# Scan input in PSUM, B and C repeated by DMA, GpSimd's product tied to VectorE's next multiply, skip and gate on VectorE in PSUM

## The chip, the cores and the metric

One core of one Trainium2 chip runs the whole program. The metric is the device time of one execution in microseconds, the median of the runs shown.

## What is computed

The program is an audio tower: a patch embedding, one attention block, one mixture of experts, four state-space (Mamba) layers, and a second mixture of experts. The change touches the state-space layers (and one constant that the embedding stage used to load for them). Of the reference only this matters:

```python
xz = jnp.einsum('bld,ed->ble', u, p['in_proj_w'])
x, z = jnp.split(xz, 2, axis=-1)
...
x = sum((p['conv_w'][:, k] * xp[:, k:k + L, :] for k in range(D_CONV))) + p['conv_b']
x = jax.nn.silu(x)
x_dbl = jnp.einsum('bld,ed->ble', x, p['x_proj_w'])
dt, Bm, Cm = jnp.split(x_dbl, [DT_RANK, DT_RANK + D_STATE], axis=-1)
dt = jax.nn.softplus(jnp.einsum('blr,dr->bld', dt, p['dt_proj_w']) + p['dt_proj_b'])
A = -jnp.exp(p['A_log'])
def step(h, xs):
    dA = jnp.exp(dt_t[:, :, None] * A)
    h = dA * h + (dt_t * x_t)[:, :, None] * B_t[:, None, :]
    y = jnp.einsum('bds,bs->bd', h, C_t)
...
y = ys.transpose(1, 0, 2) + x * p['D_skip']
y = y * jax.nn.silu(z)
return jnp.einsum('bld,ed->ble', y, p['out_proj_w'])
```

There are 64 sequences of 23 tokens (1472 tokens), 192 model channels, 384 inner channels, 16 states (`DS`) and 4 layers. All of it is in f32.

## The kernel before

The 384 inner channels lie as 3 groups (`DT3`) of 128 partitions. The tokens go through in 4 chunks per layer of 368 tokens (`CT`), so the stage has 16 chunks, numbered `n`. Within a chunk the work goes state by state: 16 states `s`, each with

- `decay` = exp(dt * a) on ScalarE: three instructions of 128x352, up to 4 states ahead (`DEEP`);
- `state_in` = dt_x * B on VectorE (the function `feed`, one instruction of 128x1104). B comes out of PSUM: TensorE has spread one row of B over 128 partitions there with a selection matrix (`spread_b`);
- `states`, the recurrence itself, one VectorE scan of 128x1104 over `decay` and `state_in`;
- `c_states` = states * C on GpSimd, 128x1104 ("the product" below). C was spread over the partitions by TensorE (`spread_c`) and copied to SBUF by ScalarE (`c_repeated`);
- the sum over the states on TensorE: three identity matmuls per state that accumulate in PSUM banks 0 to 2 (`reduce`, 3 states behind, `LAG`). Each appears as two rows of MATMUL, so six per state.

The front end of the next chunk (norm, input projection, convolution, x projection, dt) is cut in pieces and put between the states by the hand-written table `AT`: a piece with the number 7 stands, on each of its engines, behind state 7 of the current chunk. Each engine has its own program in this order and synchronises by semaphores. The pieces named later are: `centre` (0), `eps` (2) and `scale` (5) of the norm, `convolve` (7, 8, 9: three taps each), the `silus` (10) on ScalarE, `project_x` (11) on TensorE, `low_rank` (10) on ScalarE, `split_bc` (10) on VectorE (B and C as three bf16 parts, for exact spreading), `soften` (12) on ScalarE, `finish_dt` (14) on VectorE, and of the chunk before `add_skip` (2) on VectorE, the `gate` on GpSimd (5), `project_out` (14) on TensorE and `add_mixed` (15) on VectorE. B and C of a chunk come out of `project_x`; `split_bc` waits for it:

```python
def split_bc(n, c):
    dve.wait_ge(x_summed, n + 1)
```

VectorE runs `feed` of the next state ahead of the scan of this one; the product waits for its scan:

```python
if s + 1 < DS:
    feed(n, c, s + 1)
...
dve.tensor_tensor_scan(hs[:, s % DEEP], ...
...
pool.wait_ge(scanned, i + 1)
pool.wait_ge(c_stored, i + 1)
```

## Time and profile before

| | us |
|---|---|
| median of 3 runs | 2528.8 (2526.3 to 2532.45) |
| the profiled execution's own time | 2531.89 |
| its span, first to last instruction | 2530.1 |
| state-space stage: first `feed`, last skip | 731.0, 2220.4 of the span |
| VectorE busy | 1741.8 |
| TensorE busy | 1793.7 |
| GpSimd busy | 967.2 |
| ScalarE busy | 951.1 |

The page gives busy time over the whole span, in which four other stages lie. Within the state-space stage the question is which engine never gets to rest, and, since a VectorE instruction's duration includes the time in which it stands still once issued, whether equal instructions take equal times. So the timeline and the groups by shape say more than the busy shares.

### The profile page before, as it was taken

To read this page: it belongs to the slowest core of one execution; us is meant where nothing else is said; L and a number is where in the kernel's file an instruction comes from. 1 tells how busy PE (TensorE), PEld (TensorE's weight loads), DVE (VectorE), ACT (ScalarE), POOL (GpSimd) and SP (SyncE) were. 2 spreads that over 40 slices of the span, in tenths; PEclk is the share of its full clock that TensorE was granted. 3 is DMA by queue.
4 is the path that set the end of the run, shared out by engine and by line. 5 is a ranking of instruction groups with operands and counts; after the bars stand their busy time and mean duration, and the time that the engine had idled before them with its cause. 6 is when DMAs were issued, how large, how long until landed. Compare 5 with 4: busy or idle time off the path is not lost. (4 is left out here: it accounts for less than half of the span.)

```text
span 2530.1 us, 23877 instructions
## 1 busy us (share of the span) xinstructions
PE 1793.7 (71%) x7388; PEld 1136.7 (45%) x7388; DVE 1741.8 (69%) x1739; ACT 951.1 (38%) x1953; POOL 967.2 (38%) x463
## 2 busy tenths in 40 slices
PE   7988882888367766766766766767667666673993
PEld 3566772455233433433433433333333333352993
DVE  3155532111469998998998998998998998932442
ACT  0132232111145445444544544544544535321331
POOL 3122213000414544544554554554554554813003
PEclk9898875889578888888988988988988978875997
DMA  9100001232200000000000000000000000033112
GB/s 216 59 1 0 0 0 44 71 90 60 65 0 1 1 0 12 0 0 5 2 0 11 0 0 7 1 0 11 1 0 5 1 0 0 0 75 126 37 41 68
DMA packets 34635, 64.08 MB, mean 25 GB/s; under 512 B 6988, under 2 KB 28512, under 8 KB 33304
## 3 DMA queue, kind: packets, MB, share of 16 engines
q1 hardware_dynamic: 27875, 50.93, 7.6%
q0 software_dynamic: 6656, 11.91, 1.6%
q8 instruction: 48, 0.79, 0.1%
q14 instruction: 56, 0.46, 0.1%
HBM read 45.59 MB, written 17.20 MB: 25 GB/s over the span
## 5 line engine op out<-in xcount | busy, mean ns | idle before, releaser
L1772 POOL TENSOR_TENSOR c_states<-states,c_repeated 128x1104 f32<-128x1104 f32 x256 | 701.1, 2742 | 760.0 <-DVE states L1735 740.9
L1735 DVE TENSOR_TENSOR_SCAN states<-decay,state_in 128x1104 f32<-128x1104 f32 x256 | 812.0, 3172 | 8.5 <-issue 8.5
L1502 PE MATMUL banks<-c_states,const_ident 128*128 128x368 f32 x1536 | 636.6, 559 | 158.2 <-DVE y L1704 83.2
L1502 PEld LDWEIGHTS banks<-c_states,const_ident 128*128 128x128 f32 x1536 | 335.5, 226 | 351.8 <-DVE y L1704 89.1
L1621 ACT ACTIVATE decay<-dt,a_neg 128x352 f32<-128x352 f32 x768 | 393.3, 576 | 106.8 <-DVE dt L1677 106.0
L1721 DVE TENSOR_TENSOR state_in<-dt_x,banks 128x1104 f32<-128x1104 f32 x256 | 329.2, 1286 | 16.1 <-PE banks L1490 13.0
L1627 ACT ACTIVATE c_repeated<-banks 128x368 f32<-128x368 f32 x256 | 119.9, 468 | 304.6 <-PE banks L1495 304.0
L1429 PE MATMUL banks<-ss_un,layer_in 96*128 96x368 f32 x384 | 152.6, 540 | 76.3 <-DVE conv_sum L1649 44.3
L967 DVE TENSOR_TENSOR moe_expert_hidden<-moe_gate_silu,banks 128x460 f32<-128x460 f32 x32 | 20.3, 633 | 202.9 <-ACT moe_gate_silu L949 202.9
L1429 PEld LDWEIGHTS banks<-ss_un,layer_in 96*128 96x128 f32 x384 | 77.8, 213 | 148.9 <-DVE conv_sum L1649 65.6
L1495 PE MATMUL banks<-bc_parts,const_spread 96*128 96x368 bf16 x256 | 91.1, 356 | 65.9 <-ACT c_repeated L1627 65.9
L923 PE MATMUL banks<-moe_slot_inputs,moe_expert_in 96*128 96x460 f32 x256 | 119.1, 626 | 18.1 <-issue 14.7
L106 PE MATMUL banks<-resid,const_mean 96*96 96x368 f32 x64 | 42.4, 815 | 123.3 <-DVE resid L1710 121.0
L1181 POOL DMA_INDIRECT combine_gathered<-results,moe_gather_rows x48 | 46.2, 963 | 183.6 <-PEq L1158 160.2
L1490 PE MATMUL banks<-bc_parts,const_spread 96*128 96x368 bf16 x256 | 90.8, 356 | 23.7 <-DVE state_in L1721 19.7
L295 PE MATMUL banks<-patches,patch_w 96*96 96x368 f32 x256 | 81.9, 484 | 17.4 <-DVE patches L270 17.4
L1078 PE MATMUL banks<-moe_slot_inputs,moe_tile_in 96*128 96x128 f32 x720 | 87.9, 280 | 1.2 <-ACT moe_slot_inputs L1095 1.2
L1495 PEld LDWEIGHTS banks<-bc_parts,const_spread 96*128 96x128 bf16 x256 | 27.3, 107 | 136.4 <-ACT c_repeated L1627 90.2
L923 PEld LDWEIGHTS banks<-moe_slot_inputs,moe_expert_in 96*128 96x128 f32 x256 | 54.9, 219 | 74.3 <-issue 73.2
L1078 PEld LDWEIGHTS banks<-moe_slot_inputs,moe_tile_in 96*128 96x128 f32 x720 | 86.7, 196 | 1.9 <-ACT moe_slot_inputs L1095 1.9
L1649 DVE SCALAR_TENSOR_TENSOR conv_sum<-banks,layer_conv,conv_sum 128x352 f32<-128x352 f32 x144 | 80.4, 559 | 10.2 <-ACT conv_sum L1553 6.8
L978 POOL DMA_DIRECT2D results<-moe_expert_results x8 | 10.1, 1268 | 196.4 <-DVE moe_expert_results L959 196.4
(248 smaller groups left out, 2498.0 us busy)
## 6 DMA issues: line engine op xcount, KB each, us to landing
signal<-in_x SPq DMA_DIRECT2D x4, 2109.4 KB, 16.4
moe_expert_in<-in_moe_in SPq DMA_DIRECT2D x8, 768.0 KB, 7.5
moe_all_in<-in_moe_in SPq DMA_DIRECT2D x1, 4608.0 KB, 24.3
moe_all_out<-in_moe_out SPq DMA_DIRECT2D x1, 4608.0 KB, 35.8
moe_expert_out<-in_moe_out SPq DMA_DIRECT2D x8, 384.0 KB, 9.1
slots<-zeros SPq DMA_DIRECT2D x1, 2880.0 KB
moe_slot_rows<-slots SPq DMA_DIRECT2D x30, 96.0 KB, 1.9
results<-moe_tile_results SPq DMA_DIRECT2D x30, 96.0 KB, 1.6
```

Of the source, the lines that this page charges most:

```text
L295: mm = pe.matmul(banks[k][0:DH, 0:CT], w[:, p, k * DH:(k + 1) * DH], patches[c % 2][:, p].rearrange("c b t -> c (b t)"), start=(p == 0), s ...
L923: mm = pe.matmul(banks[2 * (n % 2) + part][:, 0:CAP], wi[e % 2][:, k, o:o + 128], xt[e % 2][:, k], start=(k == 0), stop=(k == 1))
L1078: mm = pe.matmul(banks[2 * u + h // FIRST][:, h % FIRST * TS:(h % FIRST + 1) * TS], wi[u][:, k, h * 128:(h + 1) * 128], xt[u][:, k], start ...
L1429: mm = pe.matmul(banks[6 + m % 2][:, 0:CT], in_w[:, k, m * 128:(m + 1) * 128], un[:, k], start=(k == 0), stop=(k == 1))
L1490: pe.matmul(banks[3 + s % 2][:, 0:CT], consts["spread"][:, s], bc[:, c % 2], start=True, stop=True).then_inc(b_spread, 1)
L1495: pe.matmul(banks[5][:, 0:CT], consts["spread"][:, DS + s], bc[:, c % 2], start=True, stop=True).then_inc(c_spread, 1)
L1502: mm = pe.matmul(banks[d][:, 0:CT], consts["ident"][:], prod[:, s % DEEP, d * CT:(d + 1) * CT], start=(s == 0), stop=(s == DS - 1))
L1621: last = act.activation(da[:, s % DEEP, d, :, 1:], dt[:, c % 2, d].rearrange("p (b t) -> p b t", t=T)[:, :, 1:], ACT.Exp, scale=a_neg[:, d ...
L1627: act.activation(cs[:, s % DEEP], banks[5][:, 0:CT], ACT.Copy).then_inc(c_stored, 1)
L1721: dve.tensor_tensor(dbx[:, s % DEEP].rearrange("p (d t) -> p d t", d=DT3), dtx[:, c % 2], banks[3 + s % 2][:, 0:CT].unsqueeze(1).broadcast ...
L1735: dve.tensor_tensor_scan(hs[:, s % DEEP], da[:, s % DEEP].rearrange("p d b t -> p (d b t)"), dbx[:, s % DEEP], 0.0, ALU.mult, ALU.add).the ...
L1772: pool.tensor_tensor(prod[:, s % DEEP].rearrange("p (d t) -> p d t", d=DT3), hs[:, s % DEEP].rearrange("p (d t) -> p d t", d=DT3), cs[:, s ...
```

## The change

- B and C are no longer spread by TensorE. ScalarE stores the x projection whole (`store_x`, 44 rows), one DMA writes its first 32 rows to HBM, and eight DMAs per chunk (four quarters of four states, for B and for C) read them back repeated over the 128 partitions, into `b_repeated` and `c_repeated` (128x16x368 each). `split_bc`, `store_mid`, both spreads and ScalarE's copy of C go. The queue of SyncE gets a program written out chunk by chunk.
- `feed` reads two SBUF operands (dt_x and B) and writes PSUM banks 3 to 5; the scan reads `decay` from SBUF and its input from PSUM. There is one such input, so `feed` of state s+1 comes behind the scan of state s, and the scan behind its own `feed`.
- GpSimd's product of state s waits until VectorE has done `feed` of state s+1 (not just for its own scan). `states` has two buffers, not four.
- Skip and gate both run on VectorE, in PSUM, behind state 1 (before: skip behind state 2, gate on GpSimd behind state 5). The first `reduce` of a chunk waits for the gate of the chunk before.

```diff
@@ AT
-    "low rank": 10, "store mid": 13, "soften": 12,
-    "centre": 0, "eps": 2, "scale": 5, "convolve": (7, 8, 9), "split": 10, "finish": 14, "mixed": 15, "skip": 2,
-    "gate": 5,
+    "store x": 10, "soften": 12,
+    "centre": 0, "eps": 2, "scale": 5, "convolve": (7, 8, 9), "finish": 14, "mixed": 15, "skip": 1,
@@ tiles
-        dbx = sb("state_in", [128, DEEP, DT3 * CT])
-        hs = sb("states", [128, DEEP, DT3 * CT])
-        cs = sb("c_repeated", [128, DEEP, CT])
+        fed_in = psum[:, 3:6].rearrange("p b c -> p (b c)")[:, 0:DT3 * CT]
+        hs = sb("states", [128, 2, DT3 * CT])
@@ SyncE
+            def repeat_states(n, c, q):
+                if not is_first(n):
+                    sp.wait_ge(fed, DS * (n - 1) + QS * (q + 1))
+                    sp.wait_ge(produced, DS * (n - 1) + QS * (q + 1))
+                states = slice(QS * q, QS * (q + 1))
+                for tile, first, landed in ((bt, 0, b_landed[q]), (ct, DS, c_landed[q])):
+                    rows = bc_rows[c % 2, first + QS * q:first + QS * (q + 1)]
+                    sp.dma_start(tile[:, states], rows.unsqueeze(0).broadcast_to([128, QS, CT])).then_inc(landed, 16)
+
+            def chunk_loads(n, l, c):
+                sp.wait_ge(xd_stored, n + 1)
+                sp.dma_start(bc_rows[c % 2], xd[0:2 * DS]).then_inc(bc_written, 16)
+                sp.wait_ge(bc_written, 16 * n + 16)
+                for q in range(NQ):
+                    if c == 1 and q == NQ - 1:
+                        sp.wait_ge(added, n)
+                        sp.dma_start(out_p[:], params_out[l]).then_inc(out_landed, 16)
+                    repeat_states(n, c, q)
...
@@ TensorE
             def reduce(n, s):
-                if s == 0:
-                    pe.wait_ge(skipped, DT3 * n + 1)
+                if s == 0 and not is_first(n):
+                    pe.wait_ge(gated, n)
...
-                    if s + LEAD < DS:
-                        spread_b(n, c, s + LEAD)
-                    elif not is_last(n):
-                        spread_b(n + 1, c + 1, s + LEAD - DS)
-                    spread_c(n, c, s)
@@ ScalarE
+            def store_x(n):
                 act.wait_ge(x_summed, n + 1)
                 act.wait_ge(dt_summed, DT3 * n + 1)
...
+                act.activation(xd[:], banks[6][0:XD, 0:CT], ACT.Copy).then_inc(xd_stored, 1)
@@ VectorE
+            def add_skip_and_gate(n, l, c):
                 dve.wait_ge(reduced, DS * (n + 1) + 1)
                 dve.wait_ge(out_landed, 16 * l + 16)
+                for d in range(DT3):
+                    dve.scalar_tensor_tensor(banks[d][:, 0:CT], xa[:, c % 2, d], skip[:, d:d + 1], banks[d][:, 0:CT],
+                                             ALU.mult, ALU.add).then_inc(skipped, 1)
                 dve.wait_ge(out_summed, n + 1)
+                dve.wait_ge(z_silued, DT3 * (n + 1))
...
+                    dve.wait_ge(skipped, DT3 * n + d + 2)
+                    last = dve.tensor_tensor(yg[:, d], banks[d][:, 0:CT], zs[:, c % 2, d], ALU.mult)
...
             def feed(n, c, s):
                 i = DS * n + s
-                dve.wait_ge(b_spread, i + 1)
+                dve.wait_ge(b_landed[s // QS], 16 * n + 16)
                 if s == 0:
                     dve.wait_ge(dtx_ready, n + 1)
-                if not (is_first(n) and s < DEEP):
-                    dve.wait_ge(scanned, i - DEEP + 1)
-                dve.tensor_tensor(dbx[:, s % DEEP].rearrange("p (d t) -> p d t", d=DT3), dtx[:, c % 2],
-                                  banks[3 + s % 2][:, 0:CT].unsqueeze(1).broadcast_to([128, DT3, CT]), ALU.mult).then_inc(fed, 1)
+                if not (is_first(n) and s == 0):
+                    dve.wait_ge(scanned, i)
+                dve.tensor_tensor(fed_in.rearrange("p (d t) -> p d t", d=DT3), dtx[:, c % 2],
+                                  bt[:, s].unsqueeze(1).broadcast_to([128, DT3, CT]), ALU.mult).then_inc(fed, 1)
@@ GpSimd
-                    pool.wait_ge(scanned, i + 1)
-                    pool.wait_ge(c_stored, i + 1)
+                    if is_last(n) and s == DS - 1:
+                        pool.wait_ge(scanned, i + 1)
+                    else:
+                        pool.wait_ge(fed, i + 2)
+                    pool.wait_ge(c_landed[s // QS], 16 * n + 16)
```

How the rows move on the engines is seen at three places. The first is VectorE in the loop body, behind states 1 and 2 of a chunk. In these listings the scan is printed as SCALAR_TENSOR_TENSOR, and L1721 (before) and L1684 (after) are `feed`; the bracket names the semaphores waited for (a semaphore that shares its number with one of an earlier stage is printed by that one's name). Before:

```order
L1720 REGISTER_ALU [waits b_spread]
L1721 TENSOR_TENSOR state_in<-dt_x,banks 128x1104 [waits scanned]
L1735 SCALAR_TENSOR_TENSOR states<-decay,state_in 128x1104 [waits c_states_ready,decay_ready,state_in_ready]
L1716 REGISTER_ALU
L1721 TENSOR_TENSOR state_in<-dt_x,banks 128x1104 [waits scanned,b_spread]
L1735 SCALAR_TENSOR_TENSOR states<-decay,state_in 128x1104 [waits c_states_ready,decay_ready,state_in_ready]
L136 TENSOR_SCALAR ss_var_eps<-banks 92x4 [waits patch_b_landed]
L1704 SCALAR_TENSOR_TENSOR y<-conv_silu,layer_out,banks 128x368 [waits mixer_summed,patches_padded,c_states_summed]
L1704 SCALAR_TENSOR_TENSOR y<-conv_silu,layer_out,banks 128x368 x2
```

And of the changed kernel:

```order
L1684 TENSOR_TENSOR banks<-dt_x,b_repeated 128x1104 [waits scanned,exps_turned_done]
L1691 REGISTER_ALU
L1695 SCALAR_TENSOR_TENSOR states<-decay,banks 128x1104 [waits c_states_ready,decay_ready,state_in_ready]
L1659 ISA [waits c_states_summed]
L1661 SCALAR_TENSOR_TENSOR banks<-conv_silu,layer_out,banks 128x368 [waits patches_sorted]
L1661 SCALAR_TENSOR_TENSOR banks<-conv_silu,layer_out,banks 128x368 x2
L1664 REGISTER_ALU [waits mixer_summed]
L1666 ISA [waits scores_masked]
L1667 TENSOR_TENSOR y<-banks,gate_silu_z 128x368 [waits y_skip_ready]
```

The skip has moved one state up, the gate follows it, and each scan now waits for the `feed` in the row ahead of it, which itself reads two SBUF tiles.

The second is GpSimd's products in the first chunk, before:

```order
L1757 MEMSET dt_low_rank 96x368 [waits exps_stored]
L1772 TENSOR_TENSOR c_states<-states,c_repeated 128x1104 [waits c_stored,scanned,exps_stored]
L1772 TENSOR_TENSOR c_states<-states,c_repeated 128x1104 [waits c_stored,scanned] x3
L1772 TENSOR_TENSOR c_states<-states,c_repeated 128x1104 [waits c_states_summed,c_stored,scanned] x12
L1381 UNCONDITIONAL_BRANCH
```

and of the changed kernel:

```order
L1714 MEMSET layer_dt_w 44x384
L1726 TENSOR_TENSOR c_states<-states,c_repeated 128x1104 [waits context_normed,state_in_ready] x4
L1726 TENSOR_TENSOR c_states<-states,c_repeated 128x1104 [waits c_states_summed,context_turned_done,state_in_ready] x4
L1726 TENSOR_TENSOR c_states<-states,c_repeated 128x1104 [waits c_states_summed,context_stored,state_in_ready] x4
L1726 TENSOR_TENSOR c_states<-states,c_repeated 128x1104 [waits c_states_summed,out_summed,state_in_ready] x4
```

The wait is now on `state_in_ready` (VectorE's multiply of the next state) and on the quarter of C, whose four semaphores carry old names here.

The third is ScalarE in the first chunk, from its state 10 on, where the chunk's dt is made (L1585 and L1587 are its exp and log). Before:

```order
L1570 ACTIVATE dt_low_rank<-banks 12x368
L1621 ACTIVATE decay<-dt,a_neg 128x16x22 x3
L1627 ACTIVATE c_repeated<-banks 128x368
L1621 ACTIVATE decay<-dt,a_neg 128x16x22 x3
L1627 ACTIVATE c_repeated<-banks 128x368
L1582 ACTIVATE dt_in<-banks,layer_conv 128x368
```

and of the changed kernel:

```order
L1555 ACTIVATE x_projected<-banks 44x368
L1600 ACTIVATE decay<-dt,a_neg 128x16x22 x6
L1563 ACTIVATE dt_in<-banks,layer_conv 128x368
L1564 ACTIVATE dt_exp<-banks,layer_conv 128x368
L1563 ACTIVATE dt_in<-banks,layer_conv 128x368
L1564 ACTIVATE dt_exp<-banks,layer_conv 128x368
```

The copies of C are gone; `decay` of state 11 still stands behind the store of the x projection, and `decay` of state 13 behind the exp and log of dt.

## Rows read from the trace of the kernel before

**Rows 1.** Busy us in the state-space stage: PE, PEld, DVE, ACT, POOL; clock; DMA.

```profile
731.00:2215.00 1484.00, 1028.65 (x3169) 560.93 (x3169) 1387.84 (x902) 712.94 (x1385) 766.87 (x270) 0.84 0.01 3
```

**Rows 2.** Group of the small squares on TensorE, in the same stretch.

```profile
L113 PE MATMUL banks<-const_mean,ss_sq 96*92 96x1 f32 x240 | 23.8, 229 | 10.5 <-ACT ss_sq L132 10.5
```

**Rows 3.** Groups of VectorE, equal shapes together: count, busy, mean ns, idle before.

```profile
L1735 DVE TENSOR_TENSOR_SCAN states<-decay,state_in 128x1104 f32<-128x1104 f32 x256 | 812.0, 3172 | 8.5 <-issue 8.5
L1721 DVE TENSOR_TENSOR state_in<-dt_x,banks 128x1104 f32<-128x1104 f32 x256 | 329.2, 1286 | 16.1 <-PE banks L1490 13.0 <-DVE dt_x L1680 2.3
...
L1649 DVE SCALAR_TENSOR_TENSOR conv_sum<-banks,layer_conv,conv_sum 128x336 f32<-128x336 f32 x48 | 27.3, 568 | 1.7
...
L1710 DVE TENSOR_TENSOR resid<-resid,banks 96x368 f32<-96x368 f32 x32 | 15.3, 517 | 8.0 <-PE banks L1481 8.0
L148 DVE TENSOR_TENSOR ss_xn<-ss_xc,banks 96x736 f32<-96x736 f32 x16 | 14.2, 888 | 2.2 <-PE banks L121 2.2
...
L1670 DVE TENSOR_SCALAR dt_rounding<-dt_exp 128x1104 f32<-128x1104 f32 x16 | 11.3, 706 | 3.6 <-ACT dt_exp L1585 3.6
```

**Rows 4.** Timeline of VectorE: start us, duration us.

```profile
1129.04 1.27 DVE L1721 TENSOR_TENSOR state_in<-dt_x,banks 128x1104 f32<-128x1104 f32 x1
1130.23 3.81 DVE L1735 TENSOR_TENSOR_SCAN states<-decay,state_in 128x1104 f32<-128x1104 f32 x1
```

**Rows 5.** Timeline of GpSimd, the same states.

```profile
1129.19 2.53 POOL L1772 TENSOR_TENSOR c_states<-states,c_repeated 128x1104 f32<-128x1104 f32 x1 [2.39 <-DVE states L1735]
1134.12 2.53 POOL L1772 TENSOR_TENSOR c_states<-states,c_repeated 128x1104 f32<-128x1104 f32 x1 [2.40 <-DVE states L1735]
```

**Rows 6.** Lines L1721 and L1735: duration ns min/median/max of all.

```profile
L1721 DVE TENSOR_TENSOR state_in<-dt_x,banks x256: 1270/1287/1305, 731.0 to 2204.1; 128x1104 f32<-128x1104 f32 x128
...
L1735 DVE TENSOR_TENSOR_SCAN states<-decay,state_in x256: 2441/2974/4699, 733.5 to 2208.7; 128x1104 f32<-128x1104 f32 x128
```

**Rows 7.** Line L1680, once per chunk: first and last start us.

```profile
L1680 DVE TENSOR_TENSOR dt_x<-dt,conv_silu x16: 1307/1307/1310, 729.6 to 2132.1; 128x1104 f32<-128x1104 f32 x16
```

**Rows 8.** Timeline of VectorE, two of the dt steps.

```profile
1187.45 3.51 DVE L1672 TENSOR_TENSOR dt_rounding<-dt_exp,dt_rounding 128x1104 f32<-128x1104 f32 x1
1190.99 1.31 DVE L1674 TENSOR_TENSOR dt_rounding<-dt_in,dt_rounding 128x1104 f32<-128x1104 f32 x1
```

**Rows 9.** Timeline of TensorE behind the last tap of a chunk.

```profile
1157.67 3.85 PE L1429 MATMUL banks<-ss_un,layer_in 96*128 96x368 f32 x8 [1.57 <-DVE conv_sum L1649]
...
1161.93 2.34 PE L1502 MATMUL banks<-c_states,const_ident 128*128 128x368 f32 x6
1164.20 2.05 PE L1436 MATMUL banks<-conv_silu,layer_conv 128*44 128x368 f32 x6
```

**Rows 10.** Timeline of ScalarE, the same chunk, states 10 to 13.

```profile
1166.29 0.47 ACT L1570 ACTIVATE dt_low_rank<-banks 12x368 f32<-12x368 f32 x1 [1.94 <-PE banks L1436]
1166.78 1.54 ACT L1621 ACTIVATE decay<-dt,a_neg 128x352 f32<-128x352 f32 x3
...
1177.58 1.53 ACT L1621 ACTIVATE decay<-dt,a_neg 128x352 f32<-128x352 f32 x3
```

**Rows 11.** Waits of VectorE in the stage: total us, times, longest.

```profile
DVE bc_parts L1659 <- PE banks L1436: 64.2, 15, 5.1
```

**Rows 12.** Timeline of TensorE at the start of a chunk.

```profile
1199.87 2.74 PE L106 MATMUL banks<-resid,const_mean 96*96 96x368 f32 x4 [8.41 <-DVE resid L1710]
```

**Rows 13.** DMA issues: count, KB each, us to landing.

```profile
moe_expert_in<-in_moe_in SPq DMA_DIRECT2D x8, 768.0 KB, 7.5
...
moe_expert_out<-in_moe_out SPq DMA_DIRECT2D x8, 384.0 KB, 9.1
```

**Rows 14.** Timeline of VectorE at the end of the stage.

```profile
2213.36 0.95 DVE L1710 TENSOR_TENSOR resid<-resid,banks 96x368 f32<-96x368 f32 x2
2220.43 1.61 DVE L1704 SCALAR_TENSOR_TENSOR y<-conv_silu,layer_out,banks 128x368 f32<-128x368 f32 x3 [6.12 <-PE banks L1502]
```

More of the change, by code:

```diff
@@ L279, in _ @@
             pool.wait_ge(zeroed, 1)
-            pool.wait_ge(const_landed, 16 * len(const_srcs))
-            pool.tensor_copy(consts["spread"][:], part_rows[:].unsqueeze(2).broadcast_to([6 * DS, 2 * DS, 128])).then_inc(spread_made, 1)
         @block.tensor
@@ L1318, in state_space @@
         zs = sb("gate_silu_z", [128, 2, DT3, CT])
-        dtr = sb("dt_low_rank", [DH, CT])
-        rest = sb("bc_rest", [2 * DS, CT])
-        mid = sb("bc_mid", [2 * DS, CT], BF16)
-        bc = sb("bc_parts", [3 * 2 * DS, 2, CT], BF16)
+        xd = sb("x_projected", [XD, CT])
+        QS = 4
+        NQ = DS // QS
+        bt = sb("b_repeated", [128, DS, CT])
+        ct = sb("c_repeated", [128, DS, CT])
         xb = sb("dt_in", [128, DT3, CT])
@@ L1349, in state_space @@
         x_summed = sem("x_proj_summed")
-        dtr_stored = sem("dt_low_rank_stored")
-        bc_step = sem("bc_step")
-        bc_mid_stored = sem("bc_mid_stored")
+        xd_stored = sem("x_projected_stored")
+        bc_written = sem("bc_rows_written")
+        b_landed = [sem(f"b_states{q}_landed") for q in range(NQ)]
+        c_landed = [sem(f"c_states{q}_landed") for q in range(NQ)]
         low_rank_zeroed = sem("low_rank_zeroed")
@@ new lines, in chunk_loads @@
+            def chunk_loads(n, l, c):
[7 more added lines that the diff above has]
+                    repeat_states(n, c, q)
+                if c == NC - 1 and not is_last(n):
+                    sp.wait_ge(dt_stored, DT3 * (n + 1) + 1)
+                    sp.dma_start(in_p[:], params_in[l + 1]).then_inc(in_landed, 16)
+                    sp.dma_start(conv_p[:], params_conv[l + 1]).then_inc(in_landed, 16)
+                    sp.dma_start(dtw[2 * DS:XD, :], dt_w[l + 1]).then_inc(in_landed, 16)
@@ L1416, in _ @@
+            for n in range(NC * LAYERS):
+                chunk_loads(n, n // NC, n % NC)
         @block.tensor
@@ L1523, in _ @@
                 start(0, 0, 0, s)
-            for s in range(LEAD):
-                spread_b(0, 0, s)
             all_chunks(pe, states)
@@ L1600, in start @@
                     silus(n, c)
-                if s == AT["low rank"]:
-                    low_rank(n)
-                if s == AT["store mid"]:
-                    store_mid(n, c)
+                if s == AT["store x"]:
+                    store_x(n)
                 if s == AT["soften"]:
@@ L1726, in states @@
                     i = DS * n + s
-                    if s + 1 < DS:
-                        feed(n, c, s + 1)
-                    elif not is_last(n):
-                        feed(n + 1, c + 1, 0)
+                    feed(n, c, s)
                     dve.wait_ge(fed, i + 1)
                     dve.wait_ge(decayed, i + 1)
-                    if not (is_first(n) and s < DEEP):
-                        dve.wait_ge(produced, i - DEEP + 1)
-                    dve.tensor_tensor_scan(hs[:, s % DEEP], da[:, s % DEEP].rearrange("p d b t -> p (d b t)"), dbx[:, s % DEEP], 0.0,
+                    if not (is_first(n) and s < 2):
+                        dve.wait_ge(produced, i - 1)
+                    dve.tensor_tensor_scan(hs[:, s % 2], da[:, s % DEEP].rearrange("p d b t -> p (d b t)"), fed_in, 0.0,
                                            ALU.mult, ALU.add).then_inc(scanned, 1)
@@ L1746, in _ @@
                 start(0, 0, s)
-            feed(0, 0, 0)
             all_chunks(dve, states)
             last = NC * LAYERS - 1
-            add_skip(last, LAYERS - 1, NC - 1)
+            add_skip_and_gate(last, LAYERS - 1, NC - 1)
             add_mixed(last, NC - 1)
@@ L1772, in states @@
                     pool.tensor_tensor(prod[:, s % DEEP].rearrange("p (d t) -> p d t", d=DT3),
-                                       hs[:, s % DEEP].rearrange("p (d t) -> p d t", d=DT3),
-                                       cs[:, s % DEEP].unsqueeze(1).broadcast_to([128, DT3, CT]), ALU.mult).then_inc(produced, 1)
-                    if s == AT["gate"] and not is_first(n):
-                        gate(n - 1, (c - 1) % NC)
+                                       hs[:, s % 2].rearrange("p (d t) -> p d t", d=DT3),
+                                       ct[:, s].unsqueeze(1).broadcast_to([128, DT3, CT]), ALU.mult).then_inc(produced, 1)
             all_chunks(pool, states)
-            gate(NC * LAYERS - 1, NC - 1)
 def normalise_tokens(nc, tag, banks, consts, src, dst):
@@ L1868, in audio_tower @@
         consts = {name: sb("const_" + name, shape, dt) for name, (shape, dt) in CONSTS.items()}
-        consts["spread"] = sb("const_spread", [6 * DS, 2 * DS, 128], BF16)
         def show(tile):
@@ L1881, in audio_tower @@
         slots0, results0 = dram("slots0", E * CAP + 2 * N), dram("results0", E * CAP)
+        bc_rows = nc.dram_tensor("bc_rows", (2, 2 * DS, CT), F32, kind="Internal").ap()
         slots1, results1 = dram("slots1", NT * TS), dram("results1", NT * TS)
-        embed(nc, banks, stream, a["x"], a["tok_w"], a["tok_b"], consts, {name: a[name] for name in (*CONSTS, "part_rows")},
+        embed(nc, banks, stream, a["x"], a["tok_w"], a["tok_b"], consts, {name: a[name] for name in CONSTS},
               (slots0[0:E * CAP], slots1))
```

94 lines of the change are left out of this document (16 added, 78 removed).

## The prediction

> **What bounds the kernel now.** I read the stage's busy times first: VectorE is busy 1388 of 1484 us, TensorE 1029, GpSimd 767, ScalarE 713, with a mean granted clock of 0.84 [rows 1]. So VectorE is the candidate. Next its groups and the spread of single lines: part of its busy time is standing still, for the scan takes 3.17 us on average [rows 3] and 2.44 at best, 4.70 at worst, while `feed`, equally wide, takes 1.27 to 1.31 every time [rows 6].
>
> The timeline says where the scan's spread comes from. One product runs from 1129.19 to 1131.72; the scan beside it is issued at 1130.23 and ends at 1134.04; the next product starts at 1134.12 [rows 4, 5]. That scan takes 3.81 us, and 2.32 of them lie behind the product's end. The product begins 0.08 behind the scan's end. So scan and product never overlap: the product reads two SBUF tiles, the scan too, and whichever comes second stands until the first is through. `feed`, which has one SBUF and one PSUM input, lies inside the first product at its normal 1.27 us. The same collision is seen in the dt steps: L1672, two SBUF inputs, takes 3.51 beside a product, L1674, of the same kind, 1.31 without one [rows 8]. A state therefore costs scan + product = 1134.12 - 1129.19 = 4.93 us. Around the 16 states of a chunk come the front end's pieces and one long wait: `split_bc` waits 64.2/15 = 4.3 us a chunk for the x projection [rows 11]. From the first to the last `dt_x` there are 15 chunk periods: (2132.1 - 729.6)/15 = **93.5 us** [rows 7].
>
> **What a state costs afterwards.** The scan has one SBUF input and, by what `feed` shows, does not collide; `feed` now has two and does. The product is tied to the end of the next `feed`, so that it lies beside a scan. Count from the end F of a `feed`: the product runs from F+0.08 to F+2.61 [rows 5]. The scan waits for its `feed`; steps of VectorE that depend on each other follow at 0.03 to 0.04 (1187.45 + 3.51 to 1190.99) [rows 8], where independent ones overlap by 0.08 (1129.04 + 1.27 to 1130.23) [rows 4]. An undisturbed scan takes 2.45 [rows 6], and ends at F+2.49. The next `feed` is issued at F+2.53 and would end at F+3.84; the product holds it until F+2.61, but an instruction already issued needs less from there (the scan 2.32 for 2.44 [rows 4, 6]), 1.19 for 1.31: F+3.80. So VectorE's own chain decides, **3.84 us** per state for 4.93, with little to spare.
>
> What the trace does not show is VectorE writing PSUM, and a scan reading it. Nearest rows: `feed` with one PSUM input 1.29 [rows 3], the same with both in SBUF 1.31 [rows 8]. Lower bound: 0.02 less on each, 256 x 0.04 = 10 us less; upper: each pays its fixed part twice. The 368 wide L1710 takes 0.52 [rows 3], the 1104 wide steps 1.31, which leaves 0.12 fixed: 256 x 0.24 = 61 us more. I take no difference, since the one pair there is shows none.
>
> A rule speaks against this. The Trainium skill, "VectorE: DVE Perf Modes", section on the TRN2 errata, gives 120 cycles of fixed cost for a PSUM source and 58 for SBUF. By that each scan would pay 62 cycles, 0.065 us, more: 17 us over 256. The two rows above do not bear it out, so the sum goes without.
>
> **The rest of VectorE's chunk.** centre and scale 2 x 0.89, nine taps 9 x 0.57 and gaps 5.2, mixed 2 x 0.52 [rows 3]; skip 1.6 for three [rows 14]; gate, three multiplies like L1710, 1.6; dt steps 0.7 [rows 3] + 4 x 1.31 [rows 8] and gaps 6.1 (all with no product beside them, since the product of state 14 waits for the `feed` behind them). Sum 17.3. The four steps of `split_bc` go. Before, most of these pieces lay beside a product, and cost nothing extra; now each adds its length. With 16 x 3.84 = 61.4 that is 78.7.
>
> **Where VectorE will stand.** (1) The last tap of a chunk frees TensorE for the z projections, a reduce, and the x projection: 1157.67 to 1166.25, then ScalarE stores at 1166.29 [rows 9, 10]: 8.6 us. The two spreads in it (the gap in front of 1161.93, 0.6) go: 8.0. ScalarE then needs the store, 0.5, and `decay` of state 11, 1.5, which stands behind it in its program: 10.1 us. VectorE has in that time `feed` and scan 10 and `feed` 11, 5.1. So the wait moves from `split_bc` to scan 11: **5.0 us**. At full clock throughout the TensorE part would be some 1.2 shorter; at the low clock (0.67 a matmul of this width, 2.74 for 4 [rows 12]) 4.8 longer. (2) From `decay` 11 to `decay` 13 ScalarE took 10.8 us (1166.78 to 1177.58) [rows 10], with two copies of C that go, 0.9; `decay` 13 ends some 9 us behind the end of `decay` 11, when VectorE, 3.84 x 2 on, is at scan 13: 0.9 to 2.2, I take **1.5**. (3) The skip now stands behind state 1, and waits for the last reduce of the chunk before. TensorE must first do mean 2.7, at the low clock after 8.4 idle [rows 12], a reduce 2.3 [rows 9], the 16 small squares 23.8/15 = 1.6 [rows 2], which wait for centre and ScalarE's square (two steps of 0.9 behind the first scan, 5.6 into the chunk), and the last reduce 2.3: 9.5 to 9.6. VectorE arrives at 8.6 (two states and centre). **1.0**, and about 4.5 if the clock stays low.
>
> Chunk: 78.7 + 7.5 = 86.2; the first has no skip, gate and mixed, which takes 0.3 off the mean: **85.9**. Gain 15 x 7.6 = 114.
>
> Behind the last `dt_x`: before, 2133.4 to 2213.4, 80.0 [rows 7, 14]. After, one state and mixed 4.9, 16 states 61.4, skip, gate and wait 4.0: 70.3. Gain 9.7. Then last scan to skip 7.0 [rows 14] becomes product 2.6 and reduce 2.3: gain 2.1; and the gate takes 1.6 on VectorE where on GpSimd it is as wide as a product, 2.5: 0.9. Together 12.7.
>
> **Costed at nothing.** The DMAs: per chunk 47 KB out and 8 x 736 KB back. 768 KB take 7.5 us [rows 13], so 60 us of 86 even one behind the other. The first quarter is asked for behind the store, some 28 us before `feed` 0 needs it; the last when the product of state 15 is done, 4 us into the chunk, and is needed at state 12. If this cover is gone, each us late is a us per chunk. SyncE's queue also carries the layer weights behind the last quarter of chunk 3, to be there at state 6, 25 us on. What ScalarE and TensorE are spared per state is work that VectorE did not wait for.
>
> **Sum.** 2531.9 - 114 - 12.7 = 2405; the profiled execution stands 3 above the median, so I say **2405**.
>
> **Rivals.**
> - As above, mechanism and sizes (57%): 2370 to 2440. Its lower end is stalls (1) and (2) at their small values, 15 x 1.8 = 27 less, and 10 of PSUM.
> - The state costs more than 3.84 (20%): `feed` must pay its whole 1.31 behind the product, 2.61 + 1.31 = 3.92 (+20), or PSUM costs up to +61: 2425 to 2470. For it: product and scan end within 0.12 of each other. Against: the scan's 2.32 behind a release.
> - TensorE's clock sinks where the spreads no longer fill its gaps (12%): (1) +4.8, (3) +3.5, 8.3 x 15 = 125 at most: 2440 to 2530. For it: it is at the low level after 8.4 idle. Against: a state keeps about the same share of TensorE's time, the reduce of 3.84 us where it was reduce and two spreads of 4.93.
> - Faster still (6%): the waits shrink, as VectorE's later front end hides them: below 2370.
> - Slower than before (5%): the repeated rows. 384 KB took 9.1 us once [rows 13]; at 17.5 us for 736 KB the eight take 140 us per chunk, and the stage is bound by them: 2530 + 16 x 46 = 3270. It decides from 93.5/8 = 11.7 us each.
> That the change does not do what it says would show as scans of 3.2 us again, at about 2530; I give it under 1%.
>
> A measurement tells apart about 0.2%, 5 us. Range 2365 to 2475: it leaves out the DMA case, most of the low clock case, and the tails. Chances: faster 0.93, same 0.01, slower 0.06.
>
> **What would show it.** Right: scans all 2.45, `feed` 1.3 to 1.4, products at 3.84 spacing; a wait of VectorE for `decay` of about 5 us once a chunk; a `dt_x` period of 86. Wrong: `feed` over 1.5 (collision), VectorE waiting for a landing of B, MATMULs of 0.67 in the reduces.

## The result and the profile after

The changed kernel takes **2350.1 us** (median of 4 runs, 2342.8 to 2354.5) against 2528.7: a ratio of 0.929, with a 95% interval of 0.926 to 0.932. It is faster by 178.6 us, where 124 were forecast, and the time lies 15 us below the range. The profiled execution took 2347.0 with a span of 2345.3.

The stage's busy times, in the columns of [rows 1]:

```profile
728.00:2030.00 1302.00, 908.06 (x2655) 480.79 (x2655) 1192.80 (x884) 596.22 (x1114) 639.75 (x254) 0.89 0.20 75
```

From the first multiply to the last are 1302 us (727.9 to 2029.9), where there were 1473 [rows 6]. VectorE is still the engine that hardly rests: it is busy for 1193 of 1302 us. TensorE has 908, GpSimd 640, ScalarE 596, and the granted clock is 0.89.

The groups of VectorE that answer to [rows 3], and the spread of the two main lines, which answers to [rows 6]:

```profile
L1695 DVE TENSOR_TENSOR_SCAN states<-decay,banks 128x1104 f32<-128x1104 f32 x256 | 628.1, 2453 | 72.9 <-ACT decay L1600 64.0
L1684 DVE TENSOR_TENSOR banks<-dt_x,b_repeated 128x1104 f32<-128x1104 f32 x256 | 336.0, 1312 | 15.8 <-DVE states L1695 2.8
...
L1661 DVE SCALAR_TENSOR_TENSOR banks<-conv_silu,layer_out,banks 128x368 f32<-128x368 f32 x48 | 25.9, 602 | 19.3 <-PE banks L1494 19.3
...
L1667 DVE TENSOR_TENSOR y<-banks,gate_silu_z 128x368 f32<-128x368 f32 x48 | 22.9, 533 | 0.0
```

```profile
L1684 DVE TENSOR_TENSOR banks<-dt_x,b_repeated x256: 1303/1317/1319, 727.9 to 2029.9; 128x1104 f32<-128x1104 f32 x128
...
L1695 DVE TENSOR_TENSOR_SCAN states<-decay,banks x256: 2453/2453/2455, 729.3 to 2031.3; 128x1104 f32<-128x1104 f32 x128
```

The scan is down from 3.17 us to 2.45 every single time. The multiply (`feed`) now has two SBUF inputs and writes PSUM, and takes 1.31, never above 1.32. So neither is ever held up by a product.

VectorE and GpSimd over two states, as [rows 4, 5]:

```profile
1238.36 0.13 DVE L135 TENSOR_SCALAR ss_var_eps<-banks 92x4 f32<-92x4 f32 x1
1238.55 1.32 DVE L1684 TENSOR_TENSOR banks<-dt_x,b_repeated 128x1104 f32<-128x1104 f32 x1
1239.90 2.45 DVE L1695 TENSOR_TENSOR_SCAN states<-decay,banks 128x1104 f32<-128x1104 f32 x1
1242.46 1.32 DVE L1684 TENSOR_TENSOR banks<-dt_x,b_repeated 128x1104 f32<-128x1104 f32 x1
```

```profile
1239.94 2.52 POOL L1726 TENSOR_TENSOR c_states<-states,c_repeated 128x1104 f32<-128x1104 f32 x1 [1.31 <-DVE banks L1684]
1243.93 2.51 POOL L1726 TENSOR_TENSOR c_states<-states,c_repeated 128x1104 f32<-128x1104 f32 x1 [1.47 <-DVE banks L1684]
```

A state is 1242.46 - 1238.55 = 3.91 us where it was 4.93 [rows 5]. The products start 0.04 and 0.12 behind the starts of the scans (1239.90 and 1243.81) and lie beside them. Between the end of a scan and the multiply that depends on it are 0.11 us (1239.90 + 2.45 to 1242.46), between a multiply and its scan 0.03. The small eps step, 0.13 us at 1238.36, starts before its scan's end and costs nothing: from the multiply at 1234.65 (given with the waits below) to the one at 1238.55 are also 3.90 us.

The chunk period, as [rows 7], is (1962.8 - 726.5)/15 = **82.4 us** for 93.5:

```profile
L1640 DVE TENSOR_TENSOR dt_x<-dt,conv_silu x16: 1307/1307/1309, 726.5 to 1962.8; 128x1104 f32<-128x1104 f32 x16
```

And what VectorE waits for in the stage (total us, times, longest), as [rows 11]:

```profile
DVE states L1695 <- ACT decay L1600: 64.0, 27, 4.6
DVE banks L1661 <- PE banks L1494: 19.3, 15, 3.9
```

The wait in front of the splitting is gone, as the splitting is. Its place is taken by a wait in front of scans, for `decay`: 64.0/15 = 4.3 us a chunk. The skip waits 15.4/15 = 1.0 us a chunk (3.9 of the 19.3 lie at the end of the stage).

In states 1 and 2, 7 and 8, and 11 to 13 of one chunk VectorE reads so:

```profile
1226.96 1.30 DVE L1684 TENSOR_TENSOR banks<-dt_x,b_repeated 128x1104 f32<-128x1104 f32 x1
1228.30 2.45 DVE L1695 TENSOR_TENSOR_SCAN states<-decay,banks 128x1104 f32<-128x1104 f32 x1
1231.77 1.62 DVE L1661 SCALAR_TENSOR_TENSOR banks<-conv_silu,layer_out,banks 128x368 f32<-128x368 f32 x3 [1.02 <-PE banks L1494]
1233.30 1.43 DVE L1667 TENSOR_TENSOR y<-banks,gate_silu_z 128x368 f32<-128x368 f32 x3
1234.65 1.31 DVE L1684 TENSOR_TENSOR banks<-dt_x,b_repeated 128x1104 f32<-128x1104 f32 x1
...
1254.80 1.32 DVE L1684 TENSOR_TENSOR banks<-dt_x,b_repeated 128x1104 f32<-128x1104 f32 x1
1256.15 2.45 DVE L1695 TENSOR_TENSOR_SCAN states<-decay,banks 128x1104 f32<-128x1104 f32 x1
1258.52 1.75 DVE L1624 SCALAR_TENSOR_TENSOR conv_sum<-banks,layer_conv,conv_sum 128x352 f32<-128x352 f32 x3
1260.18 1.31 DVE L1684 TENSOR_TENSOR banks<-dt_x,b_repeated 128x1104 f32<-128x1104 f32 x1
...
1274.84 1.32 DVE L1684 TENSOR_TENSOR banks<-dt_x,b_repeated 128x1104 f32<-128x1104 f32 x1
1280.75 2.45 DVE L1695 TENSOR_TENSOR_SCAN states<-decay,banks 128x1104 f32<-128x1104 f32 x1 [4.59 <-ACT decay L1600]
...
1288.83 2.45 DVE L1695 TENSOR_TENSOR_SCAN states<-decay,banks 128x1104 f32<-128x1104 f32 x1 [0.30 <-ACT decay L1600]
```

From the multiply at 1226.96 to that at 1234.65 are 7.69 us: a state of 3.91, the wait of 1.02 and 2.76 for skip and gate together. From 1254.80 to 1260.18 are 5.38: a state and 1.47 for taps that last 1.75. Scan 11 waits 4.59 us, scan 13 0.30.

### The profile page after: what moved, and what is told of

Its sections match the earlier page's. It is cut to its first block and busy times, and to the rows that moved or that the text cites. A ratio compares the mean times of both kernels' runs of the same rounds, so it can differ in the third digit from the quotient of the medians.

```text
span 2345.3 us, 22287 instructions
## 1 busy us (share of the span) xinstructions
PE 1670.0 (71%) x6876; PEld 1054.3 (45%) x6876; DVE 1551.1 (66%) x1723; ACT 833.6 (36%) x1681; POOL 831.2 (35%) x445
## 3 DMA queue, kind: packets, MB, share of 16 engines
q1 hardware_dynamic: 46963, 148.15, 19.4%
## 5 line engine op out<-in xcount | busy, mean ns | idle before, releaser
L1726 POOL TENSOR_TENSOR c_states<-states,c_repeated 128x1104 f32<-128x1104 f32 x256 | 644.7, 2519 | 706.7 <-DVE banks L1684 701.9
L1494 PE MATMUL banks<-c_states,const_ident 128*128 128x368 f32 x1536 | 599.4, 531 | 211.6 <-POOL c_states L1726 162.5
L1695 DVE TENSOR_TENSOR_SCAN states<-decay,banks 128x1104 f32<-128x1104 f32 x256 | 628.1, 2453 | 72.9 <-ACT decay L1600 64.0
L1494 PEld LDWEIGHTS banks<-c_states,const_ident 128*128 128x128 f32 x1536 | 309.1, 211 | 480.6 <-POOL c_states L1726 239.5
L1600 ACT ACTIVATE decay<-dt,a_neg 128x352 f32<-128x352 f32 x768 | 381.2, 575 | 161.3 <-DVE dt L1637 129.0
L1684 DVE TENSOR_TENSOR banks<-dt_x,b_repeated 128x1104 f32<-128x1104 f32 x256 | 336.0, 1312 | 15.8 <-DVE states L1695 2.8
L917 PE MATMUL banks<-moe_slot_inputs,moe_expert_in 96*128 96x460 f32 x256 | 117.1, 617 | 19.4 <-issue 16.5
L1097 ACT ACTIVATE moe_tile_hidden<-banks,moe_tile_b_in 128x128 f32<-128x128 f32 x180 | 49.8, 374 | 87.8 <-PE banks L1072 87.8
L105 PEld LDWEIGHTS banks<-resid,const_mean 96*96 96x96 f32 x64 | 15.5, 270 | 133.2 <-issue 111.0
L943 ACT ACTIVATE moe_gate_silu<-banks 128x460 f32<-128x460 f32 x32 | 17.7, 553 | 151.0 <-PE banks L917 151.0
L289 PEld LDWEIGHTS banks<-patches,patch_w 96*96 96x96 f32 x256 | 42.8, 168 | 56.2 <-DVE patches L267 17.4
```

The source lines that it names most:

```text
L105: mm = pe.matmul(self.mean_bank[0:DH, 0:CT], self.consts["mean"][:, 0:DH], src[:, k], start=(k == 0), stop=(k == 1))
L289: mm = pe.matmul(banks[k][0:DH, 0:CT], w[:, p, k * DH:(k + 1) * DH], patches[c % 2][:, p].rearrange("c b t -> c (b t)"), start=(p == 0), s ...
L917: mm = pe.matmul(banks[2 * (n % 2) + part][:, 0:CAP], wi[e % 2][:, k, o:o + 128], xt[e % 2][:, k], start=(k == 0), stop=(k == 1))
L1494: mm = pe.matmul(banks[d][:, 0:CT], consts["ident"][:], prod[:, s % DEEP, d * CT:(d + 1) * CT], start=(s == 0), stop=(s == DS - 1))
L1600: last = act.activation(da[:, s % DEEP, d, :, 1:], dt[:, c % 2, d].rearrange("p (b t) -> p b t", t=T)[:, :, 1:], ACT.Exp, scale=a_neg[:, d ...
L1684: dve.tensor_tensor(fed_in.rearrange("p (d t) -> p d t", d=DT3), dtx[:, c % 2], bt[:, s].unsqueeze(1).broadcast_to([128, DT3, CT]), ALU.mu ...
```

## The experiments

All of them compute the whole reference, except that E9 has idle memsets added. The kernel before ran beside each: 2527.5 in the runs of E1 to E4, 2528.8 in those of E5 to E8, 2526.0 in those of E9 and E10.

### E1: the product waits for its own scan

```diff
-                    if is_last(n) and s == DS - 1:
-                        pool.wait_ge(scanned, i + 1)
-                    else:
-                        pool.wait_ge(fed, i + 2)
+                    pool.wait_ge(scanned, i + 1)
```

> The changed kernel, except that GpSimd's product of a state again waits for its own scan and not for VectorE's multiply of the next state. Theory A (the tie is what keeps product and multiply apart): the product is released 0.08 us behind the scan's end, the multiply starts 0.11 behind it, so the product comes first and the multiply stands for about 2.5 us in the states with nothing between. A state becomes 2.45 + 0.08 + 2.53 + 1.2 = 6.3 us for 3.91; pieces between states hide some of it: 2350 + about 500 = 2850, multiplies (L1684) near 3.7 us in the median. Theory B (the tie does nothing, the gain is the scan's single SBUF input and the lighter TensorE and ScalarE): 2350, multiplies stay at 1.3.

Measured 2741.5 (2739.2 to 2743.3), ratio 1.085 (1.083 to 1.088). VectorE and GpSimd in a state with nothing between, and in one with taps:

```profile
1299.18 2.45 DVE L1695 TENSOR_TENSOR_SCAN states<-decay,banks 128x1104 f32<-128x1104 f32 x1
1301.74 3.67 DVE L1684 TENSOR_TENSOR banks<-dt_x,b_repeated 128x1104 f32<-128x1104 f32 x1
1305.44 2.45 DVE L1695 TENSOR_TENSOR_SCAN states<-decay,banks 128x1104 f32<-128x1104 f32 x1
...
1309.48 2.18 DVE L1684 TENSOR_TENSOR banks<-dt_x,b_repeated 128x1104 f32<-128x1104 f32 x1
```

```profile
1301.71 2.52 POOL L1723 TENSOR_TENSOR c_states<-states,c_repeated 128x1104 f32<-128x1104 f32 x1 [3.74 <-DVE states L1695]
```

The product, released 0.08 behind the scan, starts 0.03 before the multiply, which then takes 3.67: it ends 1.18 behind the product. From scan to scan a state without a piece is 6.26 us. With taps between, the multiply is still held for 0.9 (2.18 for 1.31). Over all states:

```profile
L1684 DVE TENSOR_TENSOR banks<-dt_x,b_repeated 128x1104 f32<-128x1104 f32 x256 | 747.0, 2918 | 15.7 <-DVE states L1695 2.8
```

Theory A; the 2850 were too much, since the pieces between states hide more than I counted: the state with taps takes no longer than the one without, 6.25 from scan to scan (1305.44 to 1311.69, the next scan). So with the rest of the change in place the tie is worth 391 us, and without it that rest is a loss of 8.5%.

### E2: the scan's input in SBUF

```diff
-        fed_in = psum[:, 3:6].rearrange("p b c -> p (b c)")[:, 0:DT3 * CT]
+        fed_in = sb("state_in", [128, DT3 * CT])[:]
```

> The changed kernel, except that the single buffer of the scan's input lies in SBUF and not in PSUM. Theory A (the scan collides with a product as soon as it has two SBUF inputs, and does not with one): scan, product and multiply all exclude each other, a state is about 2.4 + 2.5 + 1.3 = 6.2 us: 2850 to 2950, whichever of scan and product is first. Theory B (PSUM matters only by its access time): the scan gets 0.01 us shorter, the multiply as much: about 2345.

Measured 2732.6 (2727.6 to 2734.3), ratio 1.082 (1.079 to 1.085). GpSimd's product is released at the same moment as the scan. In most states it comes second: its mean is 4.47 us. The group, and one case:

```profile
L1726 POOL TENSOR_TENSOR c_states<-states,c_repeated 128x1104 f32<-128x1104 f32 x249 | 1111.9, 4465 | 543.3 <-DVE state_in L1684 543.3
```

```profile
1314.44 4.73 POOL L1726 TENSOR_TENSOR c_states<-states,c_repeated 128x1104 f32<-128x1104 f32 x1 [1.24 <-DVE state_in L1684]
```

```profile
1314.40 2.46 DVE L1695 TENSOR_TENSOR_SCAN states<-decay,state_in 128x1104 f32<-128x1104 f32 x1
1317.33 3.01 DVE L1684 TENSOR_TENSOR state_in<-dt_x,b_repeated 128x1104 f32<-128x1104 f32 x1 [0.47 <-DVE states L1695]
```

The product takes 4.73 us, for 2.2 of which it is held by the scan. The multiply is held by the product in turn: 3.01 at 1317.33, which ends 1.17 behind the product. The scan itself takes 2.46 from SBUF where nothing holds it, 2.45 from PSUM: PSUM's access time has no part in this. Theory A, though its 2850 to 2950 were too much, as in E1. By the Trainium skill, "SBUF — State Buffer", section "Who interferes with whom", a VectorE instruction with two SBUF inputs contends with a GpSimd instruction that reads SBUF, and one with at most one, outside the modes that use two ports, does not. The runs agree for the scan: 2.45 us in all 256 cases with one SBUF input, and products of 4.73 behind it with two.

### E8: the repeats, with the old order of VectorE and GpSimd

The scan's input in SBUF in two buffers, the multiply one state ahead, the product tied to its own scan. Skip and gate stay on VectorE, and `states` keeps its two buffers:

```diff
-        fed_in = psum[:, 3:6].rearrange("p b c -> p (b c)")[:, 0:DT3 * CT]
+        dbx = sb("state_in", [128, 2, DT3 * CT])
...
-                    feed(n, c, s)
+                    if s + 1 < DS:
+                        feed(n, c, s + 1)
+                    elif not is_last(n):
+                        feed(n + 1, c + 1, 0)
```

> The DMA repeats (and skip and gate on VectorE) alone: the scan's input in SBUF in two buffers, the multiply one state ahead of the scan and the product tied to its own scan, as in the kernel before. Theory A (a multiply with both inputs in SBUF collides too, so it no longer hides beside the product): a state is scan + product + multiply, 2.33 + 2.45 + 1.2 = 6.0 us for 4.93: 2700 to 2750, slower than before. Theory B (taking the spreads and the splitting off TensorE, ScalarE and VectorE is itself the gain): below 2528.

Measured 2721.4 (2717.1 to 2727.6), ratio 1.077 (1.075 to 1.079). The multiply, which was 1.29 whatever GpSimd did when B came out of PSUM, is now held by the product:

```profile
1315.73 3.65 DVE L1684 TENSOR_TENSOR state_in<-dt_x,b_repeated 128x1104 f32<-128x1104 f32 x1
```

Theory A. Taking the spreads and the splitting away gives nothing by itself; it turns a multiply that hid beside the product into one that does not. With the repeats in place, PSUM and tie are a gain only together: without the tie 2741.5, without PSUM 2732.6, without both 2721.4. PSUM without the repeats has no run. In the kernel before, a multiply that reads B from PSUM and a scan that reads its input from PSUM would each have one SBUF input; but the scan's input takes banks 3 to 5, and there the spreads of B and C lay.

### E5: the gate back on GpSimd

```diff
+                    if s == 5 and not is_first(n):
+                        gate(n - 1, (c - 1) % NC)
```

with the skip written to SBUF (`yg`), and the first reduce waiting for the skip, as before the change.

> The changed kernel with the gate back on GpSimd behind the product of state 5, the skip into SBUF as before but still behind state 1; one part undone. Theory A (a two-input GpSimd instruction that is not tied to a scan collides with the multiply): VectorE is spared 1.35 us a chunk, but the gate follows a product and so meets a multiply, which stands about 2.5 us: net 1 us a chunk worse, 2350 + 15 = 2365. Theory B (moving the gate is what brought the gain beyond the forecast): 2350 + 40 or more. Theory C (the gate finds room beside the scan): 2330.

Measured 2380.2 (2377.7 to 2384.7): 30 us more than the changed kernel, between A's 15 and B's 40.

```profile
L1690 DVE TENSOR_TENSOR_SCAN states<-decay,banks 128x1104 f32<-128x1104 f32 x256 | 628.0, 2453 | 91.6 <-ACT decay L1600 82.8
L1679 DVE TENSOR_TENSOR banks<-dt_x,b_repeated 128x1104 f32<-128x1104 f32 x256 | 371.3, 1450 | 13.7
```

The multiplies are 371.3 us in sum for 336.0, one collision of 2.2 us a chunk; VectorE is spared the gate's 22.9 (L1667 above); its waits for `decay` rise from 64.0 to 82.8. The collision is as expected. The longer waits for `decay` were not in the expectation, and why they grow was not looked into. The move of the gate is thus worth 30 us to the change. It is not where the miss of the forecast lies, but for 0.4 us a chunk: the prediction had put skip and gate on VectorE at 3.2, and they cost 2.76.

### E7: every repeat twice

```diff
+                    sp.dma_start(spare[:], rows.unsqueeze(0).broadcast_to([128, QS, CT])).then_inc(spare_landed, 16)
```

> The changed kernel, each repeating DMA issued a second time into a spare tile, twelve MB a chunk for six. Theory A (the repeats are hidden and their landing of 5 to 7 us leaves room; landing alone counts, not traffic beside the engines): 2350 to 2360. Theory B (the repeats are near their limit, or traffic into SBUF slows the engines): VectorE waits for landings, 16 x 5.5 = 88 us a chunk for 82: 2430 or more, or multiplies and scans longer than 1.31 and 2.45.

Measured 2355.7 (2354.0 to 2359.6). Landing times of the changed kernel, as [rows 13], and the one wait in the stage that came with the doubling:

```profile
b_repeated<-bc_rows SPq DMA_DIRECT2D x64, 736.0 KB, 5.1
c_repeated<-bc_rows SPq DMA_DIRECT2D x64, 736.0 KB, 6.6
```

```profile
DVE banks L1690 <- issue: 1.9, 1, 1.9
```

A repeat of 736 KB lands in 5.1 to 6.6 us, below the 7.5 taken from [rows 13]. With twice the bytes VectorE's multiply waits once, 1.9 us, in the whole stage; the profile names no releaser, so that it was a landing is likely and not shown. The scan stays at 2.45 and the multiply at 1.31. The chunk period is 82.6 for 82.4, and the 5.6 us more in the whole time are hardly clear of the spread. Theory A: the repeats bear the double.

### E3: decay ahead of the silus and of the dt steps

```diff
+        AHEAD = {10: (10, 11, 12), 11: (13,), 12: (14,), 13: (), 14: ()}
...
+                    for ahead in AHEAD.get(s, (s,)):
+                        decay(ahead)
```

> The changed kernel, except that ScalarE makes decay of states 11 and 12 ahead of the silus of slot 10, and those of 13 and 14 ahead of the dt steps of slot 12. Theory A (the 4.3 us a chunk that VectorE waits for decay is a matter of ScalarE's order alone): the wait goes, 64 us in all: about 2290, and no wait in its place above 1 us a chunk. Theory B (the chain over TensorE and the dt steps is what is late): the wait turns up in front of the dt steps at slot 14, and the time stays above 2330.

Measured 2280.6 (2277.8 to 2286.8), ratio 0.903 (0.900 to 0.905): 70 us less than the changed kernel. The chunk period is 78.2 for 82.4, 63 us over 15 chunks, as much as the 64.0 of the waits. VectorE's scans have no wait for ScalarE left, and no other takes their place (the skip's waits are 19.4 in all, where they were 19.3):

```profile
L1700 DVE TENSOR_TENSOR_SCAN states<-decay,banks 128x1104 f32<-128x1104 f32 x256 | 628.0, 2453 | 9.8
```

Theory A. The chain over TensorE was not late for the dt steps, only ScalarE's order made it late for the scan.

### E10: the same order in the kernel before

> The kernel before, with only ScalarE's order changed as in the better kernel (decay of states 11 to 14 ahead). Theory A (before, VectorE's wait stood in front of the splitting, on the x projection itself, so ScalarE's order is not what is late; only the short waits for decay of state 13 go): 2520 to 2529. Theory B (the order is worth its 70 us in either kernel): 2460.

Measured 2526.2 (10 runs, 2520.4 to 2531.1) against 2526.0, ratio 0.9997 (0.998 to 1.002).

```profile
DVE bc_parts L1666 <- PE banks L1437: 64.3, 15, 7.2
```

VectorE waits for the x projection as long as before the edit, and the chunk period is 93.5 as before. Theory A: that wait came with the splitting, and the reordering was worth nothing until the change moved the wait.

### E4 and E6: skip behind state 2, and both edits

```diff
-    ... "skip": 1,
+    ... "skip": 2,
```

> The changed kernel with skip and gate behind state 2, where the skip stood before, and not behind state 1. Theory A (the skip's wait of 1.0 us a chunk for the last reduce is a matter of place): 15 us less, 2335. Theory B (the next chunk's first reduce waits for the gate, so a later gate delays the reduces and through the four product buffers VectorE): 2350 or more, with VectorE waiting for products.

> Both edits that were better singly: decay ahead on ScalarE, and skip and gate behind state 2. Theory A (the two waits of VectorE are independent): the gains add, 2281 - 12 = 2269. Theory B (without the wait for decay the later gate pushes the reduces and the products): 2281 or more.

E4: 2338.5 (2335.5 to 2339.6), 12 us less; the skip's wait is gone but for 3.9 at the end, and the chunk period is 81.4, 1.0 less. E6: **2268.2** (2265.5 to 2274.6), ratio 0.896 (0.895 to 0.898), the fastest kernel here, 82 us below the changed one. Theory A for both. What VectorE still waits for TensorE in the stage:

```profile
DVE banks L1666 <- PE banks L1495: 3.9, 1, 3.9
```

### E9: what a piece costs

```diff
+                    if s in (3, 4, 6, 10, 11, 12, 13):
+                        dve.memset(filler[:], 0.0)
```

> The better kernel (decay ahead, skip behind state 2) with a memset of 128x368 on VectorE, which nobody waits for, put behind the scan of 7 of the 8 states that have no piece there: 112 in all. Theory A (a piece between a scan and the multiply that depends on it fills the 0.11 us of that dependence and overlaps both neighbours by 0.08, so it costs its length less 0.27): with a length L of about 0.45, 112 x 0.18 = 20 us more, 2288. Theory B (a piece costs its length, as the prediction counted it): 112 x 0.45 = 50 more, 2318. Whatever L turns out to be, the two differ by 30.

Measured 2287.6 (2277.9 to 2292.7), 19 us above E6; the chunk periods, steadier than the whole time, give (1899.2 - 724.4)/15 = 78.3 against (1882.2 - 724.3)/15 = 77.2, or 1.1 a chunk and 0.16 us a memset.

```profile
L1704 DVE MEMSET filler<- 128x368 f32 x112 | 40.9, 365 | 2.9
```

```profile
1212.08 2.45 DVE L1701 TENSOR_TENSOR_SCAN states<-decay,banks 128x1104 f32<-128x1104 f32 x1
1214.56 0.36 DVE L1704 MEMSET filler<- 128x368 f32 x1
1214.84 1.29 DVE L1690 TENSOR_TENSOR banks<-dt_x,b_repeated 128x1104 f32<-128x1104 f32 x1
...
1218.93 1.29 DVE L1690 TENSOR_TENSOR banks<-dt_x,b_repeated 128x1104 f32<-128x1104 f32 x1
```

The memset lasts 0.36; a state with one takes 1218.93 - 1214.84 = 4.09, 0.18 more than without. Theory A with its length put in says 0.09, theory B 0.36. It lies between, nearer to A: the memset starts 0.03 behind the scan, not 0.08 before its end as the taps do, so that it gives back the dependence and one overlap, not two. That the whole time meets the 2288 of theory A is luck: the memset is shorter than the 0.45 assumed there, and costs more for its length. That a piece costs less than its length is shown; the figure of 0.27 holds for the pieces of this kernel and not for the memset.

## Why the prediction was wrong, step by step

Two terms of the sum failed: the length of the pieces between the states, and the size of the waits for `decay`. The mechanism was right.

**What bounds the kernel, and the collision: right.** E1, E2 and E8 show it with two SBUF inputs: scan and multiply then collide with a product. With one, neither does: the multiply of [rows 6] and the scan here. (The `feed` of [rows 4] does not quite lie inside the product, as the prediction has it: it starts 0.15 ahead of it. The reading stands.)

**What a state costs: nearly right.** 3.84 forecast, 3.91 measured. The scan from PSUM takes 2.453 against 2.441 at best before [rows 6]; the multiply 1.31 to 1.32. What was missing is the 0.11 us between the scan and the multiply that overwrites its input, where I had counted the 0.04 of the dt steps. That is 16 x 0.07 = 1.1 us a chunk in the other direction than the miss. The rule weighed there, that of the Trainium skill, "VectorE: DVE Perf Modes", section on the TRN2 errata, on the fixed cost of a PSUM source, would by an estimate have given 0.065 more per scan. The traces show at most 0.012: 2.453 from PSUM against 2.441 at best from SBUF before, and 2.444 and 2.458 in the median from SBUF in E8 and E2. The measurement decides: no such cost for this instruction.

**The rest of VectorE's chunk: this step failed.** "Now each adds its length", 17.3 us, was wrong. In the chunk shown above the pieces cost 15.0, each by the distance between the multiplies around it less 3.91: mixed 0.68, centre 0.70 (0.09 of it a scan that starts later behind its multiply), skip and gate 2.76, scale 0.62, the nine taps 4.40, dt steps 5.88, eps nothing. Each but the skip, which waits, starts 0.08 before its scan's end, lasts 0.08 beyond the next multiply's start, and fills the 0.11. Over all chunks the pieces come to 82.42 - 62.56 - 5.29 = 14.6 (period less states and waits), where the sum had 17.0 with its 0.3 for the first chunk taken off: 2.4 less. E9 shows the effect apart, with half the size for another kind of instruction. The overlap of 0.08 stood in [rows 4]; I quoted it and left it out of the pieces, and gave the term no lower bound.

**Where VectorE waits: places right, and this step failed in size.** (1) at scan 11 and (2) at scan 13 were put at 5.0 + 1.5 = 6.5; they are 64.0/15 = 4.3 a chunk together, in the chunk shown 4.59 + 0.30. ScalarE from `decay` 11 on, and TensorE from the z projections on, as [rows 9, 10]:

```profile
1278.75 0.47 ACT L1555 ACTIVATE x_projected<-banks 44x368 f32<-44x368 f32 x1 [1.13 <-PE banks L1443]
1279.13 2.97 ACT L1600 ACTIVATE decay<-dt,a_neg 128x352 f32<-128x352 f32 x6
...
1287.22 4.41 ACT L1600 ACTIVATE decay<-dt,a_neg 128x352 f32<-128x352 f32 x9
```

```profile
1268.31 3.89 PE L1494 MATMUL banks<-c_states,const_ident 128*128 128x368 f32 x6
1271.99 2.80 PE L1436 MATMUL banks<-ss_un,layer_in 96*128 96x368 f32 x8
1274.63 2.02 PE L1494 MATMUL banks<-c_states,const_ident 128*128 128x368 f32 x6
1276.58 2.05 PE L1443 MATMUL banks<-conv_silu,layer_conv 128*44 128x368 f32 x6
```

(1) The eight z matmuls take 2.80 where they took 3.85, the reduce 2.02 for 2.34: the granted clock there is 0.94 to 1.00, the higher level (2.4 GHz), behind a reduce of 3.89 us at 0.50, the lower one (1.2 GHz). That reduce also held the z matmuls up: the last tap ends at 1271.02 (`conv_sum`, 1270.47 + 0.55) and they start at 1271.99. From the last tap to the start of scan 11 are 9.7 us where 10.1 were forecast, so (1) was nearly right in this chunk.

(2) ScalarE no longer waits for the dt projections, where it waited 1.88 us before (1173.42, behind [rows 10]): from `decay` 11 to `decay` 13 are 8.1 us. The prediction had 10.8 less 0.9, which is 9.9, and wrote "some 9". This wait is 0.30 here for 1.5.

(3) at the skip was put at 1.0 and is 1.0, in part by luck: the reduce behind the mean takes 3.43 us on TensorE (1225.11) where 2.3 were counted, and the small squares and the last reduce behind it take 1.39 and 2.10 for 1.6 and 2.3. E3, E4 and E10 show that the places and their cause were read rightly.

**The sum.** Per chunk: +1.1 for the states, -2.4 for the pieces, -2.2 for the waits: 3.5 less than 85.9, 52 us over 15 chunks. The rest of the 58 between the sum and the profiled execution: 3.1 in front of the first `dt_x`, and 2.8 behind the last, where 12.7 were forecast and 15.5 came. Of the 3.1, 2.8 lie ahead of the state-space layers, and they say nothing of the change: with the same code up to there the first `dt_x` starts at 716.6 in the profiled execution of E5 and at 727.3 in that of E3, and at 720.1 in E10 where the kernel before has 729.6. The range should have reached 2350: its lower end took only the waits and PSUM at their small values, and the pieces, 2.4 x 15 = 36 us, at their full length.

Two slips of the sum change little. Skip, gate and wait behind the last `dt_x` are 1.6 + 1.6 + 1.0 = 4.2 and not 4.0. And 2405 is the sum for the profiled execution; if that stands 3 above the median, the forecast for the median was 2402.

**Costed at nothing: right.** The repeats land in 5.1 to 6.6 us; E7 bears the double.

**The rivals.** Collision or PSUM dearer: no. TensorE's clock: it rose, from 0.84 to 0.89 in the stage. Matmuls of some 0.65 us in the reduces, given as a sign that the clock sank, are there (1268.31 above), but they were there before the change too (a reduce of 3.56 us for six at 1145.97): the sign did not tell the cases apart. The DMA case: far off, 5.1 to 6.6 us where 11.7 decide. "Faster still", at 6%, came true, and for its reason, smaller waits, only in part.
